# Graph attention on one core: slot lists replicated by DMA and y rows fetched per slot, in place of turned one-hots and dense weights

### What does this kernel compute?

```python
# x: (3125, 128) f32; src, dst: 103125 edges, sorted by dst (self loops included)
x = layernorm(x + L0(x));  x = layernorm(x + L1(x))
def L0(h):   # three hops over the graph, then a product with W
    for _ in range(3):
        x = 0.5 * (segment_sum((x * norm_out)[src], dst) * norm_in) + 0.5 * h
    return x @ W.T
def L1(x):   # attention over the edges
    h = relu(concat(x[src], x[dst]) @ W1 + b1)      # = relu(p[src] + q[dst])
    w = sigmoid(h @ W2 + b2)
    return layernorm(x + segment_sum(w[:, None] * x[src], dst)) * gamma + beta
```

### Which lines change?

Slots are turned once per target block (13 units at a time) on PE, stored to DRAM, and a DMA per unit reads its list back into all partitions; DVE compares it with the row number to make the turned one-hot. The fetch brings y rows too, which ACT copies; the sum is then weights times fetched rows, in four column groups of one bank, folded once a block. The weights' subtraction and product are separate steps with other work between. The units begin three batches later, and the order within a batch is new on PE and DVE.

```diff
+    LEAD = UNITS + 3
+            def load_slots(u):                       # SP
+                i, m = divmod(u, UNITS)
+                sp.wait_ge(slots_stored, 16 * (i + 1))
+                if u >= 3:
+                    sp.wait_ge(turned_ready, u - 2)
+                sp.dma_start(slots_here[u % 3][:, :], slot_rows[i, m:m + 1, :].broadcast_to([P, 8 * P]))\
+                  .then_inc(slots_loaded[u % 3], 16)
...
+            def turn_pair(u):                        # DVE
+                dve.wait_ge(slots_loaded[u % 3], 16 * (u // 3 + 1))
+                if u >= 2:
+                    dve.wait_ge(rows_psum, 2 * (u - 1))
+                for a in range(2):
+                    z = nc.vector.tensor_scalar(turned_hot[u % 2][:, a * 4 * P:(a + 1) * 4 * P],
+                                                slots_here[u % 3][:, a * 4 * P:(a + 1) * 4 * P],
+                                                row_no[:, a:a + 1], None, ALU.is_equal)
+                z.then_inc(turned_ready, 1)
 def attend(b, first):                               # DVE, u = b - LEAD
-                    weigh((b - 1) // BPS, (b - 1) // BPS % 2, (b - 1) % BPS)
-                    weigh_pair(j - 2)
-                    mark_pair(j + 1)
+                    split_weights(b - 1)
+                    split_pair(u - 2)
+                    spread_weights(b - 1)
+                    weigh_pair(u - 2)
+                    score_pair(u - 1)
+                    turn_pair(u + 1)
                 scores(n, n % 2, q)
-                    score_pair(j - 1)
+                    mark_pair(u - 1)
                 if b >= 2:
                     add_sums(b - 2, q, first)
...
-                if q == BPS - 1 and n + 1 < POOLED:
+                if q == 2 and n + 1 < POOLED:
                     targets(n + 1, (n + 1) % 2)
...
             def fetch_pair(u):                       # PE
-                pe.wait_ge(turned_ready, 2 * u + 2)
+                pe.wait_ge(turned_ready, u + 1)
...
                 if u:
                     pe.wait_ge(pair_z_ready, u)
...
                 z.then_inc(pair_psum, 1)
+                for a in range(2):
+                    if u:
+                        pe.wait_ge(rows_copied, 2 * u - 1 + a)
+                    for t in range(2):
+                        z = nc.tensor.matmul(bank[3 + a][:, t * 2 * D:(t + 1) * 2 * D],
+                                             turned_hot[u % 2][:, (2 * a + t) * P:(2 * a + t + 1) * P],
+                                             y_table[:, source_block(u, a), :], start=True, stop=True)
+                    z.then_inc(rows_psum, 1)
-            def spread_pair(u):                      # 8 products of 64 columns
-            def leave_rest(u):                       # 1 product of 256 columns
             def sum_pair(u):
+                pe.wait_ge(hot_weighed, u + 1)
+                pe.wait_ge(rows_copied, 2 * u + 2)
...
+                    for t in range(2):
+                        z = nc.tensor.matmul(
+                            bank[7][:, t * 2 * D:(t + 1) * 2 * D],
+                            hot_weights[u % 2][:, 2 * i:2 * i + 2, :, t].rearrange("p a r -> p (a r)"),
+                            y_rows[u % 3][:, i, t * 2 * D:(t + 1) * 2 * D],
+                            start=m + i + t == 0, stop=m == UNITS - 1 and i + t == 2, skip_group_check=True)
             for b in range(BATCHES_POOLED):          # PE, u = b - LEAD
-                scored(n, n % 2, q)
-                    leave_rest(j - 3)
-                    turn_pair(j)
+                    fetch_pair(u)
                 if b >= 2:
                     sums((b - 2) // BPS, (b - 2) // BPS % 2, (b - 2) % BPS)
-                    fetch_pair(j - 1)
-                    spread_pair(j - 2)
-                    sum_pair(j - 4)
+                scored(n, n % 2, q)
+                    sum_pair(u - 2)
...
             for b in range(BATCHES_POOLED):          # ACT
-                    lower_part(j - 3)
-                    copy_turned(j)
+                    copy_rows(u - 1)
+                    pair_sigmoids(u - 1)
                 sigmoids(n, n % 2, q)
-                    upper_part(j - 2)
-                    pair_sigmoids(j - 1)
```

More of the change, by code:

```diff
@@ L62, in gnn_kernel @@
     WHOLE = 1.5 * 2 ** 23
-    assert BUCKETS % 2 == 0 and UNITS >= 13 and UNITS * (DENSE + 1) + 4 <= BATCHES_POOLED
+    LEAD = UNITS + 3
+    TOTAL = UNITS * DENSE
+    assert BUCKETS % 2 == 0 and UNITS >= 13 and LEAD + TOTAL + 3 <= BATCHES_POOLED and UNITS * 8 <= P
     assert TPS == 2 * GT and NB * TW + TW <= 2048 and NB * KW <= AWAY and BATCHES % BPS == 2
@@ L131, in gnn_kernel @@
         ohJ = [carve(region, taken, [TPS, JW], f16) for _ in range(2)]
[L132 removed]
         reused = taken[0]
[L134 removed]
         turned_hot = [carve(region, taken, [8 * P], f16) for _ in range(2)]
+        slots_here = [carve(region, taken, [8 * P], f16) for _ in range(3)]
+        hot = [carve(region, taken, [2, P, 2], f16) for _ in range(2)]
         hot_end = taken[0]
         hot_weights = [carve(region, taken, [4, HD, 2], f16) for _ in range(2)]
[L138 to L139 removed]
+        y_rows = [carve(region, taken, [2, 4 * D], f16) for _ in range(3)]
+        turned_slots = [carve(region, taken, [P], f16) for _ in range(2)]
         slots = [carve(region, taken, [UNITS, 8], f16) for _ in range(2)]
         att = carve(region, taken, [DENSE, D])
[L142 removed]
         q_pair = [carve(region, taken, [2, D], f16) for _ in range(2)]
@@ L224, in gnn_kernel @@
         taken = [0]
-        marks = carve(stage, taken, [4, P, 2], f16)
+        marks = carve(stage, taken, [2, P, 2], f16)
         key_marks = carve(stage, taken, [NB + 1, CW], f16)
@@ L232, in gnn_kernel @@
         earlier = carve(stage, taken, [P], f16)
-        minus16 = carve(stage, taken, [P], f16)
+        att_parts = carve(stage, taken, [4 * D])
+        fold = carve(stage, taken, [3 * HD])
+        row_no = carve(stage, taken, [2])
         units = carve(stage, taken, [2 * BUCKETS], f16)
@@ L276, in gnn_kernel @@
         y16 = [sb(f"y16{i}", [P, 2, D], f16) for i in range(2)]
+        spare = t1 + t2
+        unused = [PQ[i // 2][:, i % 2 * D:(i % 2 + 1) * D] for i in range(4)]
         ident16 = sb("ident16", [P, P], f16)
@@ L386, in gnn_kernel @@
         hot_ready = sem("hot_ready")
-        hot_turned = sem("hot_turned")
+        slots_turned = sem("slots_turned")
+        slots_copied = sem("slots_copied")
+        slots_stored = sem("slots_stored")
+        slots_loaded = [sem(f"slots_loaded{i}") for i in range(3)]
+        rows_psum = sem("rows_psum")
+        rows_copied = sem("rows_copied")
+        weights_split = sem("weights_split")
+        pair_weights_split = sem("pair_weights_split")
         turned_ready = sem("turned_ready")
@@ L420, in gnn_kernel @@
         chain = {n: sem(f"chain_{n}") for n in (
-            "prep", "weights", "start", "hop0", "hop1", "hop2", "norm", "verdict", "last", "s_set", "s_edges", "s_nodes", "s_last",
-            "keys", "where", "sort", "pairs")}
+            "prep", "hop0", "hop1", "hop2", "norm", "verdict", "last", "s_set", "s_edges", "s_nodes", "s_last",
+            "keys", "where", "sort")}
         block = ctx.enter_context(nc.Block())
@@ L612, in targets_of, with store_slots @@
                                  .rearrange("(a r) k -> r a k", a=2)).then_inc(q_loaded[i % 2], 16)
[L614 to L624, removed]
+            def store_slots(i):
+                sp.wait_ge(slots_copied, i + 1)
+                sp.dma_start(slot_rows[i].rearrange("m (a k) -> (m a) k", k=P), turned_slots[i % 2][0:UNITS * 8, :])\
+                  .then_inc(slots_stored, 16)
+            def load_slots(u):
[5 more added lines that the diff above has]
+                  .then_inc(slots_loaded[u % 3], 16)
+            window(0, 0)
+            window(1, 1)
+            for j, table in enumerate((p_table, y_table)):
+                sp.dma_start(table[:, :, :], src_split[:, j * 2 * D:(j + 1) * 2 * D]
+                             .rearrange("(b p) k -> p b k", p=P)).then_inc(tables_loaded, 16)
+            for b in range(BATCHES_POOLED):
+                n, q = divmod(b, BPS)
+                if q == 0 and 2 <= n + 1 < POOLED:
+                    window(n + 1, (n + 1) % 2)
+                i, o = divmod(b - 6, UNITS)
+                if o == 0 and i < DENSE:
+                    targets_of(i)
+                i, o = divmod(b - UNITS, UNITS)
+                if o == 0 and 0 <= i < DENSE:
+                    store_slots(i)
+                if 0 <= b - UNITS < TOTAL:
+                    load_slots(b - UNITS)
             for g, (b0, b_end) in enumerate(LAST_GROUPS):
@@ L695, in _ @@
             nc.gpsimd.tensor_copy(ident16[:, :], ident[:, :]).then_inc(ident16_set, 1)
[L696 to L701, removed]
+            nc.gpsimd.memset(fold[:, 0:HD], 0.0)
+            nc.gpsimd.tensor_tensor(fold[:, HD:2 * HD], ident[:, 0:HD], ident[:, HD:P], ALU.add)
```

(162 more changed lines are left out.)

73 lines of the change are left out of this document (31 added, 42 removed).

### What did one profiled run look like?

How to read it: one execution, slowest core, us unless ns; L and a number is a source line. 1 busy time by engine, 2 the same in 40 slices (tenths; PEclk the granted TensorE clock), 3 DMA queues, 4 the chain that set the end, 5 groups by cost and what they waited for, 6 DMA issues and landing times.

```text
span 1304.3 us, 36998 instructions
## 1 busy us (share of the span) xinstructions
PE 970.1 (74%) x11698; PEld 795.7 (61%) x11699; DVE 984.9 (76%) x4238; ACT 514.3 (39%) x1489; POOL 681.7 (52%) x713
## 2 busy tenths in 40 slices
PE   2666666699999993547788777788888777888850
PEld 1565566477888882325666666676666566667730
DVE  7988888766445563588778788887778788888957
ACT  1455555511000232004444444454444444455626
POOL 5000000393000446777777777777667767767742
PEclk9999999899999996556778787887788788788955
DMA  3000000000000223733443444443334333434421
GB/s 88 1 0 0 0 0 0 1 1 2 1 1 5 55 56 93 214 111 106 115 116 111 124 115 114 119 116 110 100 111 114 110 106 101 121 100 122 122 62 51
DMA packets 72386, 97.69 MB, mean 75 GB/s; under 512 B 30072, under 2 KB 49708, under 8 KB 72236
## 3 DMA queue, kind: packets, MB, share of 16 engines
q0 software_dynamic: 26112, 71.34, 19.1%
q1 hardware_dynamic: 46124, 24.43, 6.8%
HBM read 89.20 MB, written 6.52 MB: 73 GB/s over the span
## 4 chain that ended last, share of the span: by engine, by line
PE 42%; DVE 28%; issue 15%; POOL 11%; ACT 2%; DVEq 1%; DMA 1%; ACTq 0%; SPq 0%; POOLq 0%
PE bank L1574 14%; POOL region L786 11%; DVE stage L882 5%; DVE region L1155 4%; PE bank L1512 4%; PE bank L1616 4%; PE bank L1612 3%; DVE region L1214 3%; PE bank L1643 3%; PE bank L1715 2%; PE bank L1514 2%; DVE region L1256 2%; DVE aggT L882 1%; DVE region L1269 1%; PE bank L1684 1%
## 5 line engine op out<-in xcount | busy, mean ns | idle before, releaser
L786 POOL DMA_INDIRECT region<-src_split,region x544 | 558.0, 1026 | 190.8 <-issue 159.0
L1574 PE MATMUL bank<-U,region 128*128 128x256 f16 (+1 forms) x1875 | 226.1, 275 | 13.1 <-DVE U L1016 6.9
L1574 PEld LDWEIGHTS bank<-U,region 128*128 128x128 fp8e4 x1875 | 182.8, 98 | 45.1 <-DVE t L1051 6.9
L1612 PE MATMUL bank<-region,ident 128*128 128x512 f16 x272 | 105.3, 477 | 120.5 <-DVE region L1189 56.0
L1214 DVE SCALAR_TENSOR_TENSOR region<-bank,vec 128x128 f32<-128x128 f32 x468 | 108.1, 287 | 77.2 <-issue 61.8
L1841 ACT CAST region<-bank 128x500 f32 x202 | 119.9, 593 | 95.9 <-PE bank L1514 73.2
L1155 DVE SCALAR_TENSOR_TENSOR region<-bank,vec 128x128 f32<-128x128 f32 x544 | 125.0, 286 | 39.1 <-PE bank L1616 37.4
L1512 PE MATMUL bank<-stage 128*128 128x175 f16 x544 | 92.3, 255 | 52.0 <-DVE stage L882 26.3
L1917 ACT CAST region<-bank 128x512 f16<-128x512 f32 x234 | 126.0, 593 | 5.8 <-PE bank L1643 4.0
L1616 PEld LDWEIGHTS bank<-region 32*128 32x128 f16 x1088 | 76.8, 109 | 80.1 <-issue 80.1
L689 POOL MEMSET region<- 128x1875 uint8 x1 | 1.7, 1660 | 227.9 <-ACT region L1841 227.9
(11 more groups left out here) (273 smaller groups left out, 2485.5 us busy)
## 6 DMA issues: line engine op xcount, KB each, us to landing
region<-src_split,region POOLq DMA_INDIRECT x544
region<-in_dst_dram SPq DMA_DIRECT2D x136, 64.0 KB
U<-src_split SPq DMA_DIRECT2D x2, 1600.0 KB, 13.0
region<-tgt_split SPq DMA_DIRECT2D x136, 16.0 KB
src_split<-y SPq DMA_DIRECT2D x25, 64.0 KB, 1.5
src_split<-pq SPq DMA_DIRECT2D x25, 64.0 KB, 1.7
tgt_split<-pq SPq DMA_DIRECT2D x25, 64.0 KB, 2.0
out_dram<-region SPq DMA_DIRECT2D x6, 256.0 KB, 2.3
```

The costliest lines, as they stand in the source:

```text
L786: nc.gpsimd.indirect_dma_start(out=G[:, p * TPS + i, :], out_offset=None, in_=src_split, in_offset=bass.IndirectOffsetOnAxis(ap=listed[n % ...
L1574: z = nc.tensor.matmul(bank[2 * (k % 2) + p][:, 0:width], count[:, h, b * P:(b + 1) * P], U[k % 2][:, h, 0:width], start=h == 0, stop=h == ...
L1612: nc.tensor.matmul(bank[q % 2][:, 0:m * P].rearrange("p (t k) -> p t k", k=P), ident16[:, :], G[:, first:first + m, half * D:(half + 1) * ...
```

### How fast was the old version?

| | |
|---|---|
| median of 3 | 1308.4 us (1306.27 to 1310.28) |
| profiled execution | 1306.16 us, span 1304.3 us |
| PE busy | 970.1 us (74%) |
| DVE busy | 984.9 us (76%) |
| ACT busy | 514.3 us (39%) |
| POOL busy | 681.7 us (52%) |
| DMA | 97.69 MB, mean 75 GB/s |
| 500 to 560 us | PE 25.8 busy, granted clock 0.51 |
| 700 to 850 us | PE 118.9, DVE 120.8, ACT 69.5, POOL 115.6 busy, clock 0.82 |
| 850 to 1000 us | PE 122.3, DVE 123.1, ACT 69.8, POOL 107.9 busy, clock 0.81 |
| 1000 to 1150 us | PE 119.5, DVE 120.9, ACT 69.4, POOL 106.5 busy, clock 0.82 |

### What happened to the run time?

Change in run time: +28.8%.

The changed kernel takes 1681.9 us (median; 1680.5 to 1685.9) against 1306.3 us for the kernel before, a ratio of 1.2876 (95% interval 1.2858 to 1.2894). That is 375.6 us more, inside the predicted range of 1470 to 1790 us and 72 us above the predicted 1610.

What follows compares the result with a forecast made beforehand. A loop making PE and DVE run in turn was to bound the kernel: 3.5 + 4.3 + 0.4 = 8.2 us a batch against 5.7, over some 120 batches +300 us, plus about 3 for the fold: 1610 us, range 1470 to 1790.

Steps and rivals of the forecast that it cites:

- POOL's gathers set the end: GpSimd's 544 gathers, 159.0 us of issue, set the end; less PE or DVE work gives back at most about 30 us.
- PE and DVE run in turn: In each batch the fetch waits for DVE's unit score and DVE waits for PE's scores behind it: +300 us.
- The sum: Length of one batch in the loop: PE's part, DVE's part and handovers, together 8.2 us against 5.7 before.
- 3.5 us of PE: PE's part of a batch: 12 fetching products, 4 row products, pooled sums about 0.3, scores 0.73 + 0.55 us.
- 4.3 of DVE: DVE's part of a batch, all but the two comparisons: 4.6 us less 0.34 for the halved mark.
- 0.4 of handovers and sigmoid: Handovers between PE and DVE and the wait for the sigmoid in each batch, about 0.4 us.
- the lower clock: PE's granted clock at 0.51, as between 500 and 560 us before; the loop would be near 10 us.
- PE idle half of the time: In the loop PE would be busy about half of the time; a stretch so idle had a clock of 0.51.
- The comparisons would take about 0.5 us: Two new DVE comparisons per unit over 512 elements, estimated at about 0.5 us, left out of DVE's part.
- the mark would halve: DVE's mark of 0.685 us per unit halves, taking 0.34 us off DVE's part of the batch.
- The fold of the summed column groups: Folding at the end of the kernel, adding about 3 us.
- The other side: The fetch's wait is met early and PE's shorter batch lets gathers run on: about 1281 us; faster had chance 0.10.

### Why was the prediction right?

The main cause is the order of two calls on PE. With the pooled scores put back ahead of the unit's fetch, and nothing else changed, the kernel takes 1321.4 us against 1681.9: 360.5 of the 375.6 us lost. In the changed order a loop closes in every batch of pooled edges, beside which one unit of the sorted (dense) edges is worked on. The unit's fetch goes into one PSUM bank and must wait until DVE has scored the previous unit out of it; PE's products for the pooled scores stand behind the fetch in PE's program; DVE's pooled scores wait for them; and DVE comes to its next unit score only behind those. In the steady stretch (700 to 1500 us) DVE waits 3.80 us and PE 3.41 us for the other in each of 90 batches of 8.89 us, where a batch of the kernel before took 5.70 us. The wait itself cannot simply be dropped: the Trainium skill, "PSUM — Partial Sum Buffer", section "PSUM bank collisions raise a hardware error", says that two engines must not use the same bank and quadrant at once, and that the hardware does not arbitrate; no run here tried it.

Point by point:

- *POOL's gathers set the end and had only about 30 us to give, and a slower loop on PE and DVE costs its full length.* Right. POOL's waits for PE to free the gathered tiles went from 29.8 to 408.9 us, while its issue time did not grow. Of the 376 us between the two spans 347.5 lie between the first and the last gather, and 28.5 behind the last, where the last batches run off.
- *PE and DVE run in turn, and of DVE's work only the new comparisons are hidden.* Right, and shown from both sides. Work put into the idle time costs nothing: with the comparisons done twice, which filled 0.5 us of DVE's wait in every batch, the kernel took 1681.6 us. Work moved out of the loop shortens it: with the row products behind the pooled scores the kernel took 1600.5 us, and with the unit score ahead of the weights 1571.5 us. With DVE's mark of the one-hots (0.43 us) ahead of its pooled scores it took 1663.6 us, which is 0.16 us a batch; the rest of the mark had covered idle time of DVE that now shows.
- *The sum: 3.5 us of PE, 4.3 of DVE, 0.4 of handovers and sigmoid, 8.2 us a batch.* The stretch measured 8.89 us: on average 4.17 of PE, 4.50 of DVE and 0.19 of handovers, with next to no wait for the sigmoid (0.3 us in 90 batches). The term that was too small is PE's, and in it the pooled scores: they were put at 0.73 + 0.55 us, as they stood in one batch of the kernel before, and took 1.77 us. The fetch was put at 1.3 and took 1.21 us, the row products at 0.4 to 0.8 and 0.83, the sums at 0.3 and 0.36. The granted clock was 0.60 in this stretch, against about 0.82 in the kernel before. The prediction named the lower clock as a risk and left it out of the sum; its price of near 10 us a batch was too high, since PE's part in the slower half of the batches, 4.4 us, makes 9.1 us with the other two terms. Together the sum was 0.7 us a batch too small, which over 117 batches is about the distance from 1610 to 1682 us; that DVE's term was 0.2 us too small and the handovers 0.2 us too large cancelled by luck.
- *PE idle half of the time, at a clock as low as 0.51.* PE was busy 494 of 800 us (62%) at a clock of 0.60, so it was idle less than half of the time. The clock was a cost of its own on top of the loop. With each unit's summing products done four times, twelve more in each batch, the clock rose to 0.78 to 0.87 and the time fell by 104.5 us to 1577.5 us. At least that much of the loss went by way of the clock. With the order put back the clock was 0.76 to 0.81 from 700 to 1150 us, so it was the loop that brought the lower one.
- *The comparisons would take about 0.5 us, and the mark would halve.* They kept DVE busy for 0.64 us (two of 360 ns, which overlap), and the mark fell only from 685 to 427 ns, not to 340. The comparisons were hidden; the mark's 0.09 us is part of what DVE's term lacked.
- *The fold of the summed column groups at the end adds about 3 us.* With the order put back, all that follows the last gather took 50.2 us against 48.7 before: 1.5 us more.
- *The other side, 1281 us, if the fetch's wait were met early and PE's shorter batch let the gathers run on.* With the pooled scores ahead of the fetch the loop is open, though the fetch still waits for DVE (161.1 us in all), and the kernel took 1321.4 us, not 1281. The change without its order is still slower than the kernel before, by a ratio of 1.0116 (1.0086 to 1.0146), though PE is busy for less time, 541 against 573 us while the gathers run. Of these 15 us the last gather starts 13.2 us later: the gathers wait 46.5 us for PE and not 29.8. In that order, too, the fetch with its wait stands ahead of the pooled sums, which free the gathered tiles, while in the kernel before the sums stood ahead of the fetch; 26 of the 46.5 us fall within 4 us behind a fetch that had waited for over 1 us. That points to the fetch's wait but does not show it, as no run moved the sums ahead of the fetch. DVE's longer busy time (621.0 us against 596.7 while the gathers run) and the lists' traffic (155 GB/s against 117) stand beside it as untested causes.

### What carries over to other kernels?

When engines work through the same batches in fixed orders, walk the semaphores once round for each wait that moves: if the thing waited for stands in the same batch, ahead of something that waits for what now stands behind the wait, the two engines run in turn, and the batch costs the sum of their work and not the larger. In this profile such a loop showed as no engine over 63% busy and two mutual waits that occurred once in every batch; the cure here was in the order, with all the work kept. A second PSUM bank for the fetch would be another way to loosen the wait; it was not tried. Price the matrix part of such a loop also at the lower clock: this one left PE idle for more than a third of the time and ran at 0.60, and filling that time raised the clock to about 0.84.

### What was not expected of the hardware?

Adding PE work made the kernel faster: twelve more products of 256 columns a batch, in PE's idle time, raised the granted clock from 0.60 to about 0.84 and took 104.5 us off (the dense sums then come out four times too large, so this only probes the clock). The mean product of the fetch went from 296 to 239 ns. The Trainium skill, "TensorE: Matmul & The Clock Gate", section "Wait — 56ns, not 53.3ns?", gives 106.7 ns from start to start for products of 128 columns at 1.2 GHz and 55.6 ns at 2.4 GHz; the trace agrees, with 0.11 and 0.06 us in neighbouring batches of the chain.

The busy share alone does not tell the clock. With the row products moved behind the pooled scores PE was busy 570 of 800 us (71%), more than the 494 of the changed kernel, and its clock was lower, 0.53 to 0.54 against 0.60; with the sums four times it was busy 587 of 800 us (73%) at about 0.84. Busy time grows by itself at the lower clock, and what else differs between these runs was not isolated.
